# Products and sums ahead of the messages in VectorE's step of the edge attention

**Profile.** How to read it: one execution, slowest core, us unless ns; L and a number is a source line. 1 busy time by engine, 2 the same in 40 slices (tenths; PEclk the granted TensorE clock), 3 DMA queues, 4 the chain that set the end, 5 groups by cost and what they waited for, 6 DMA issues and landing times. The chain is left out here.

```text
span 4650.6 us, 45625 instructions
## 1 busy us (share of the span) xinstructions
PE 3997.5 (86%) x13957; PEld 2390.4 (51%) x13957; DVE 1490.2 (32%) x3449; ACT 900.6 (19%) x2541; POOL 936.9 (20%) x913
## 2 busy tenths in 40 slices
PE   6669989999999999999998899799968888756693
PEld 3434444555555555545554677555536666624362
DVE  6662011011101101110113433422229898746004
ACT  2100011000100000010002233222224444401121
POOL 4777720000000000000000000000026777500203
PEclk8889999999999999999998899799989999967797
DMA  6795233333233323323332000134468888612232
GB/s 238 262 269 165 62 61 101 104 98 98 77 108 99 99 89 99 99 68 101 106 107 71 1 0 0 39 114 131 131 214 266 283 282 283 212 46 84 72 107 77
DMA packets 364043, 572.08 MB, mean 123 GB/s; under 512 B 70226, under 2 KB 315211, under 8 KB 360670
## 3 DMA queue, kind: packets, MB, share of 16 engines
q1 hardware_dynamic: 258578, 401.29, 26.7%
q0 software_dynamic: 53312, 116.35, 8.2%
q10 hardware_dynamic: 52033, 52.89, 3.9%
HBM read 453.59 MB, written 117.04 MB: 123 GB/s over the span
## 5 line engine op out<-in xcount | busy, mean ns | idle before, releaser
L1393 POOL DMA_INDIRECT c_rows<-kv_dram,c_idx x416 | 447.6, 1076 | 2978.1 <-ACT c_idx L1490 2832.5
L783 PE MATMUL bank<-a_ring,hr 128*128 128x448 f32 (+1 forms) x2100 | 815.5, 550 | 80.8 <-DMA a_ring<-a_dram 77.9
L783 PEld LDWEIGHTS bank<-a_ring,hr 128*128 128x128 f32 (+1 forms) x2100 | 403.6, 194 | 486.5 <-issue 471.7
L697 DVE SCALAR_TENSOR_TENSOR g_scratch<-bank,b_hh,g_scratch 128x448 f32<-128x448 f32 x70 | 47.8, 683 | 1601.6 <-PE bank L808 1601.6
L783 PE MATMUL bank<-a_ring,x 128*128 128x448 f32 (+1 forms) x1400 | 533.8, 542 | 2.9 <-ACT x L490 2.9
L421 POOL DMA_INDIRECT a_dram<-wt,addr x416 | 410.8, 987 | 195.5 <-issue 114.4
L783 PEld LDWEIGHTS bank<-a_ring,x 128*128 128x128 f32 (+1 forms) x1400 | 265.0, 190 | 267.4 <-issue 263.5
L808 PE MATMUL bank<-hT,w_hh 128*128 128x448 f32 x840 | 350.6, 540 | 2.9 <-DVE g_scratch L701 2.9
L1617 PE MATMUL bank<-c_sel,c_msg 128*128 128x128 f32 x1664 | 225.0, 291 | 65.1 <-DVE c_msg L1509 63.3
L1298 PE MATMUL bank<-wqkv,x_tile 128*125 128x512 f32 (+1 forms) x800 | 266.7, 492 | 14.0 <-ACT x_tile L1253 11.1
L1617 PEld LDWEIGHTS bank<-c_sel,c_msg 128*128 128x128 f32 x1664 | 205.0, 201 | 88.5 <-issue 54.3
(11 more groups left out here) (333 smaller groups left out, 4548.5 us busy)
## 6 DMA issues: line engine op xcount, KB each, us to landing
a_ring<-a_dram SPq DMA_DIRECT2D x140, 1120.0 KB, 5.3
c_q_win<-q_dram SPq DMA_DIRECT2D x416, 128.0 KB
kv_dram<-tab SPq DMA_DIRECT2D x25, 1792.0 KB
a_dram<-zero_row SPq DMA_DIRECT2D x7, 5600.0 KB, 19.6
a_ring<-a_dram ACTq DMA_DIRECT2D x35, 1120.0 KB, 9.8
said<-kw_dram SPq DMA_DIRECT2D x37, 512.0 KB
x_w<-in_L_ffn_w_dram SPq DMA_DIRECT2D x16, 1024.0 KB
g_scratch<-kw_dram SPq DMA_DIRECT2D x19, 512.0 KB, 7.3
```

Of the source, the lines that this page charges most:

```text
L783: mm = pe.matmul(agg_bank[n % 2][f][:, 0:CH], hr[l % 2][0:m, t, f * P:(f + 1) * P], ring[0:m, (n * KGS + g) % AG, t % KG, :], start=(t == ...
L1393: pool.indirect_dma_start(out=rows[:, u, k, :], out_offset=None, in_=kv_dram, in_offset=bass.IndirectOffsetOnAxis(ap=idx[:, u * 4 + k:u * ...
```

**Timings so far.**

| what | value |
|---|---|
| median of 3 runs | 4663.48 us |
| the profiled execution's own time | 4652.38 us |
| its span | 4650.6 us |
| TensorE busy over the span | 3997.5 us (86%) |
| VectorE busy over the span | 1490.2 us (32%) |
| ScalarE busy over the span | 900.6 us (19%) |
| GpSimd busy over the span | 936.9 us (20%) |

**Task.**

```python
q_att = jnp.einsum('nhd,rhde->rnhe', q, relation_att)
v_msg = jnp.einsum('nhd,rhde->rnhe', v, relation_msg)
aw_q_edge = q_att[etype, col_idx]
msg_edge = v_msg[etype, row_idx]
attn_score = jnp.sum(aw_q_edge * k[row_idx], axis=-1)
score = attn_score * (relation_pri[etype] / SQRT_DK)
m = jax.ops.segment_max(score, col_idx, num_segments=n)
ex = jnp.exp(score - m[col_idx])
denom = jax.ops.segment_sum(ex, col_idx, num_segments=n)
alpha = ex / denom[col_idx]
agg = jax.ops.segment_sum(alpha[..., None] * msg_edge, col_idx, num_segments=n)
```

**Change tried.** In VectorE's step, `multiply(j, u)`, the products and sums of the present four tiles, moves from the end of the step to a place ahead of `weigh(j, u)`, behind the selection of the next step and the division of a batch. `weigh`, `shift` and `normalise` follow it. No instruction is added or removed, and the other engines keep their order.

```diff
                 if has_batch(u, part) and u % 4 == 2:
                     divide(j, u)
+                if part != "tail":
+                    multiply(j, u)
                 if has_messages(u, part):
                     weigh(j, u)
                 if has_batch(u, part):
@@
                         shift(j, u)
                     if u % 4 == 1:
                         normalise(j, u)
-                if part != "tail":
-                    multiply(j, u)
```

**After the run.** Slower: a run takes 5.3% more time than it did.

The changed kernel takes 4905.88 us (median of 4 runs, 4898.65 to 4912.34) against 4658.9 us for the kernel before beside it: a ratio of 1.0533, 95% interval 1.052 to 1.0546, or 247 us more. The profiled execution spans 4907.1 us against 4650.6 us.

The account below looks back on a forecast made before the run. VectorE set the pace before; the change was to make it stop for TensorE every step. A step of 7.6 us against 5.56 over 98 steps gives 200 us, the clock another 30: 4893 us, range 4825 to 4975.

Parts of the forecast that it names:

- The direction: Whole kernel: slower by more than 0.5%, chance 0.95; within 0.5% 0.03, faster 0.02.
- the main loop: Edge stage: VectorE waits each step while TensorE gathers messages, then spreads the next queries; 7.2 us a plain step.
- the handovers between engines: Passing work between engines within a plain step of the edge stage: an estimated 0.3 us.
- the clock's share: TensorE's clock near 0.9 lengthens its 3.78 us a step by 0.3 to 0.4, another 30 us in all.
- row gathers stay clear: Gathers of rows in the edge stage stay hidden, since a longer step gives them more time.
- The division: One step of four: waiting for TensorE's transposes and standing ahead of both products, it adds 1.7 us, 0.4 a step.
- a busy share near 0.6: TensorE in the edge stage after the change: busy near 0.6, against 0.82 before.
- The sum: Edge stage: 7.6 us a step against 5.56, about 2.05 us more in 98 steps, 200 us.

**Why the prediction was right, and where it was off.**

I forecast 4893 us, slower by more than 0.5% with a chance of 0.95; 4905.88 us was measured, 5.3% slower. The direction and the main loop held. That the size came within 13 us is partly luck: the handovers between engines were taken too large and the clock's share at half of what it is, and the two errors have opposite signs. The claim that row gathers stay clear holds by a smaller margin than it sounded.

**The main cause, shown.** TensorE gathers the messages of a step and only then spreads the queries of the next. With VectorE's weighing behind the products and sums, that work no longer runs in the shadow of products and sums; a loop closes from the weighing over TensorE to the next product. With the weighing alone put back ahead of the products, and the scans left behind them, the kernel took 4688.08 us, so about 218 of the 247 us hang on the place of the weighing. The scans moved behind the sum are the other 29: with only them moved the kernel is that much slower than the kernel before (4659.2 us). The mean step with products went from 5.55 to 8.16 us, 97 times 2.61 = 253 us, which is all of it. The order decides over how many steps the loop closes. Now one weighing waits, over TensorE, for the one just before it. By the order of the code before, the same chain (gathering, spreading, product, sum, weighing, forecast at 7.2 us) led to the weighing two steps on, with a selection of 0.7 us in it, and two steps shared it: an estimated 3.9 us a step, hidden below 5.55.

**The loop's length.** Forecast 7.2 us for a plain step from durations of the kernel before: TensorE 3.78, second product 0.68, sum 1.22, weighing 1.22, handovers 0.3. Measured 6.94 to 7.02 us. The handovers were overstated: a sum and a weighing that follow each other start 1.13 us apart though each lasts 1.22.

**The division.** Forecast 1.7 us more in one step of four; measured 8.66 against 7.02 us, 1.64 more, where TensorE is at full clock. In half of the batches it is not, and the step is 10.33 us.

**Which wait counts.** VectorE's waits in the changed kernel are 207.6 us ahead of the selections, for gathered messages, and 52.5 us ahead of the products, for queries. Read as a ranking, that names the selection. The forecast put the loop through the queries, and the runs agree: with a ring of sixteen selections the 207.6 us vanished and the kernel took 4904.74 us, unchanged, since the products then waited 229.8 us for the same queries and the division 86.8 us in place of 44.0. The two waits lie side by side, and the one that ends last is the one with the small number. The other stands close behind: with TensorE spreading first and nothing else changed the kernel took 4781.86 us, with the waits of 2.3 us ahead of selections left in place.

**The clock, the term that was mis-sized.** I took a clock near 0.9 as 0.3 to 0.4 us more in every step, some 30 us. The mean clock fits, 0.88 between 3600 and 3700 us, but the cost is about 0.69 us a step, 67 us, and it comes in lumps. In plain steps the clock is 1.00 and gathering takes 2.05 us. In every batch, the gathering that follows the step with the division and TensorE's 3.9 to 4.0 us of idle time takes 3.6 to 3.8 us, about 1.8 times as long, so most of it runs at the lower of the two levels, 2.4 and 1.2 GHz. That step takes 8.57 or 9.29 us in most batches in place of 7.0. In 12 of 24 batches the clock falls already within the step with the division: gathering takes 2.51 us, spreading 3.15 in place of 1.89, and the step 10.33 us in place of 8.66; the clock is 0.80 there and 0.65 in the next step. Over eight steps (3642.16 to 3707.01 us) the three excesses, 1.57, 1.67 and 2.28 us, are 5.5 us. Why the batches take turns stays open.

The Trainium skill, "TensorE: Matmul & The Clock Gate", section "What's actually happening", has the clock set by how busy TensorE has been recently. In the steps shown the trace agrees, in that the clock falls behind idle time. The length of the last gap alone does not tell it: after 2.80 us of idle time gathering took 2.05 us in one batch and 2.51 in the one before. With the weighing put back it took 3.68 us after a gap of only 0.56 us, behind one of 2.70. Nor does the busy share of a long stretch: with the weighing put back TensorE was 0.80 busy between 3600 and 3700 us at a clock of 0.93, with TensorE spreading first 0.70 busy at 0.98. So the way I came to 0.9, from a busy share near 0.6 between two stretches of the kernel before, was no sound one, and that it hit was luck.

How much of the 247 us goes by way of the clock can be estimated from the gatherings and spreadings recorded whole: their time above 2.05 and 1.9 us adds up to 15 us in the kernel before, 68 in the changed one, 39 with the weighing put back and 18 with TensorE spreading first. Some 53 of the 247 us are then the clock. So are some 50 of the 124 us that spreading first regains. No run holds the clock and changes the order alone, so these shares are not shown.

**The sum.** Forecast were 5.56 us a step before, which is the measured 5.55, and 98 steps, which is right too, as the last six weighings have no products to delay. A plain step of 7.0 and the division's 1.64 us in one of four make 7.41, 1.86 above the step before, 180 us in 97 intervals against the 200 forecast; the clock's 67 us against 30 make up for it.

**Row gathers.** That they stay hidden held in the changed kernel, 0.3 us of wait for rows against 36.6 before. The reason, more time per step, is right only because the loop over TensorE is slower still. The weighing also releases the row gathers, and now does so later. With both of TensorE's waits removed the kernel took 4761.59 us and not the 4710 that I then expected: the products waited 126.0 us for rows and the step stuck at 6.55 us. The late weighing thus opens three loops: over the queries, 7.0 us a plain step; over the selection, 6.6 us a plain step once the first was removed; and over the rows, 13.2 us for two steps, 6.6 each, with both removed. The last closes over two steps now; by the order of the code it closed over three before, an estimated 4.6 us a step (13.2 us and a selection of 0.7, by three). Removing two of them regains 144 of 247 us. What a longer ring of rows would give back of the rest was not tried.

**What to carry to other kernels.**

Ask of every producer in a software pipeline which engines start on its result, and what they do next in their fixed order: the weighing was read by TensorE, which then had other work for VectorE behind it. Put the producer first and the work with slack last, or the pipeline's slack is spent inside one step. Do not rank waits by their sum: of several waits in one loop, the last holds it, however short, and a wait that is removed may only move; and where several loops have nearly the same length, as here 7.0, 6.6 and 6.6 us a step, curing them one by one shows less than undoing the order does. Do not take one round of a loop for all: here cheap and dear batches took turns, and the cheap one alone shows little more than half of the clock's cost.

**What was not expected of the hardware.**

- TensorE's idle time once in four steps is paid for in the work behind it: after 3.95 us of it the next sixteen matmuls took 3.68 us in place of 2.05. The busy share of a stretch does not rank its clock: between 3600 and 3800 us the clock was 0.98 and 1.00 at a share of 0.70 (TensorE spreading first), 0.93 at 0.80 and 0.81 (the weighing put back), and 0.88 and 0.90 at 0.62 and 0.63 (the changed kernel).
- From the end of GpSimd's last gather instruction (3667.29 us) to the product that the rows released (3671.13 us) it took 3.8 us, though GpSimd shows 0.94 us for a gather. The Trainium skill, "Perfetto Trace Analysis", section "DMA Instruction — SWDGE (GPSIMD)", has the profiler end such an instruction when the last descriptor is generated, not when the data has moved; by that, the trace agrees.
